# Zero-fill of the expert slots moved to SyncE during attention, token writes moved to ScalarE's queue with two buffers

**Trace summary.** One profiled execution on the slowest core, in us unless ns is written; L12 is line 12 of the kernel. 1 busy time (PEld: TensorE's weight loads), 2 busy tenths in 40 slices (PEclk: granted clock), 3 DMA queues, 4 the chain that ended last, 5 costly groups with the idle time before them and its releaser, 6 DMA issues.

```text
span 2534.4 us, 64610 instructions
## 1 busy us (share of the span) xinstructions
PE 2146.2 (85%) x19438; PEld 1778.7 (70%) x19439; DVE 1756.9 (69%) x4852; ACT 1059.5 (42%) x2481; POOL 1509.9 (60%) x1835
## 2 busy tenths in 40 slices
PE   4539999999999999999999999999995999999950
PEld 3427777777777777777777777777774888899950
DVE  3446787778777777777787777778774444455558
ACT  0004444444444444444444444444442545555530
POOL 0233666666666666666666666666664656566640
PEclk9769999999999999999999999999997999999985
DMA  7891000000000000000000000000004565411136
GB/s 168 201 192 42 16 16 16 20 12 12 13 15 18 14 12 12 12 11 16 9 9 11 11 13 12 9 11 10 11 14 149 166 186 156 141 39 32 32 78 194
DMA packets 182305, 133.69 MB, mean 53 GB/s; under 512 B 42986, under 2 KB 161413, under 8 KB 182276
## 3 DMA queue, kind: packets, MB, share of 16 engines
q10 hardware_dynamic: 89760, 62.00, 10.3%
q1 hardware_dynamic: 55908, 59.26, 7.8%
q0 software_dynamic: 36608, 12.07, 2.6%
HBM read 79.67 MB, written 68.51 MB: 58 GB/s over the span
## 4 chain that ended last, share of the span: by engine, by line
PE 58%; DVE 18%; issue 8%; POOL 4%; ACT 3%; DMA 3%; SPq 2%; ACTq 2%; DVEq 1%; POOLq 0%
PE ps L573 14%; PE ps L787 7%; PE ps L582 6%; PE ps L635 6%; PE ps L794 6%; PE ps L650 4%; PE ps L616 3%; PE ps L594 3%; ACT big L835 3%; PE ps L643 2%; PE ps L585 2%; DMA big<-slots_x 2%; DVE rc L1310 2%; DVE sums L1301 2%; POOL rs L1011 2%
## 5 line engine op out<-in xcount | busy, mean ns | idle before, releaser
L573 PE MATMUL ps<-qm,wide 128*82 128x164 f32 x4096 | 668.3, 306 | 13.7 <-DVE qm L1344 10.5
L573 PEld LDWEIGHTS ps<-qm,wide 128*82 128x82 f32 x4096 | 551.2, 152 | 37.3 <-issue 22.5
L835 ACT ACTIVATE big<-ps 82x656 f32<-82x656 f32 x512 | 364.7, 712 | 412.6 <-PE ps L573 408.0
L1224 DVE TENSOR_REDUCE mx<-ps 82x4 f32<-82x656 f32 x512 | 411.8, 835 | 61.0 <-PE ps L616 49.2
L1046 POOL DMA_INDIRECT slots_x<-x,scu x256 | 366.8, 1433 | 101.5 <-issue 101.5
L1098 POOL DMA_INDIRECT choice_y<-big,eu x228 | 264.2, 1159 | 187.6 <-DVE big L1485 86.0
L941 ACT ACTIVATE big<-ps,b1c 128x128 f32<-128x128 f32 x912 | 261.1, 368 | 243.7 <-PE ps L787 160.8
L1065 POOL TENSOR_TENSOR qk<-wide 128x656 f32<-128x656 f32 x64 | 143.5, 2242 | 273.8 <-DVE wide L1322 273.8
L787 PE MATMUL ps<-big,wide 128*128 128x128 f32 x1824 | 255.6, 284 | 20.2 <-ACT big L941 17.1
L787 PEld LDWEIGHTS ps<-big,wide 128*128 128x128 f32 x1824 | 230.4, 194 | 30.9 <-ACT big L941 27.0
L794 PE MATMUL ps<-wide,big 128*128 x1824 | 250.7, 281 | 0.3
(11 more groups left out here) (178 smaller groups left out, 3432.8 us busy)
## 6 DMA issues: line engine op xcount, KB each, us to landing
wide<-in_w SPq DMA_DIRECT2D x128, 256.0 KB
slots_x<-zeros ACTq DMA_DIRECT2D x4, 5289.0 KB, 54.3
big<-slots_x ACTq DMA_DIRECT2D x228, 64.5 KB
choice_y<-zeros ACTq DMA_DIRECT2D x32, 328.0 KB
store<-in_x SPq DMA_DIRECT2D x64, 108.0 KB
big<-choice_y ACTq DMA_DIRECT2D x16, 320.0 KB
wide<-choice_y ACTq DMA_DIRECT2D x16, 320.0 KB
slots_x<-x,scu POOLq DMA_INDIRECT x256, 3.7
```

Source lines behind the costliest of these rows:

```text
L573: ins = pe.matmul(bank(p, j, HALF, g * N, (g + 1) * N), keys[p][:, j, g, s * HALF:(s + 1) * HALF], qm[p][:, g, :], start=True, stop=True)
L835: act.activation(pT[p][:, s, 4 * half:4 * half + 4, :].rearrange("p (b g) n -> p b (g n)", b=2), R[p][0:HALF, 2 * half:2 * half + 2, 0:2 * ...
L1224: dve.tensor_reduce(mx[p][:, s, :].rearrange("p (g j r) -> p j g r", g=2, j=4)[:, b:b + 2, :, HD], R[p][0:HALF, b:b + 2, 0:2 * N].rearrang ...
```

**Old kernel.**

| what | value |
| --- | --- |
| time, median of 3 runs | 2530.44 us (2528.11 to 2534.95) |
| the profiled execution's own time | 2536.24 us |
| its span in the trace | 2534.4 us |
| busy share of the span: TensorE, VectorE, GpSimd, ScalarE | 85%, 69%, 60%, 42% |
| zeros for `slots_x`, four DMAs of ScalarE's queue | 5289 KB each, 54.3 us from issue to landing (median) |
| zeros for `slots_x`, rows past the 656th | 3612 KB, 26.7 us to landing |
| issue of that last DMA on ScalarE's queue | 29.75 us, from 146.85 us on |
| `h` of image 1 and, one pair later, of image 3 on VectorE | at 220.05 and 273.38 us |

**Reference program.**

```python
h = tok(x)                                       # (64, 36, 128): patch products, layer norm, * ln_g + ln_b
h = concatenate([h, txt], axis=1)                # (64, 164, 128)
h = h + attn(layernorm(h))                       # 8 heads, rope, softmax
# the block with the experts, on layernorm(h):
x1 = layernorm(x, ln1_g, ln1_b)
x = x + softmax(q @ k.T * dh ** -0.5) @ v @ wo
x2 = layernorm(x, ln2_g, ln2_b).reshape(B * S, H)
gate_v, gate_i = top_k(softmax(x2 @ wr), 2)
pos = ...                                        # how many choices of the same expert came before
keep = pos < C                                   # C = 656
buf = zeros((E, C, H)).at[gate_i.reshape(-1), minimum(pos, C - 1)].add(repeat(x2, 2, axis=0) * keep)
y = gelu(buf @ w1 + b1) @ w2 + b2                # per expert
out = x + (y[of each choice] * gate * keep).sum(over its two choices)
h = h + out
```

**Change tried.** The zeros no longer leave in the first stage on ScalarE's queue. SyncE writes them once all tokens are in DRAM: the 656 usable rows of each expert in four parts of 164 rows, two parts at a time, each part as two DMAs from 32 partitions with runs of 7052 bytes; between them it loads the next images, as before when `h` of the image before is done. The remaining rows follow after the fourth part. GpSimd's scatter of each of the first images waits for as many parts as images so far, instead of for all zeros. The tokens are kept in two buffers by turns, and ScalarE's queue writes them instead of GpSimd's. The semaphores of the deviations and inverse deviations (`ve_ready`, `rs_ready`) become one, `rs_step`, with the same waits; this part is left out below.

```diff
@@ -171,6 +171,7 @@
 
 
         store = sb("store", [128, 2 * B * H])
+        no_rows = store[96:128, 0:CAP * ROW // 48]
         resid = store[0:HALF, :].rearrange("p (t c) -> p t c", c=H)
         gate = sb("gate", [HALF, 2 * B * 2])
         weight = [t[:, :, :].rearrange("p t e -> p (t e)") for t in before]
@@ -190,7 +191,8 @@
         xT = [wide[:, 8 * N + i * 576:8 * N + (i + 1) * 576].rearrange("p (g c) -> p g c", g=2) for i in range(2)]
         tokT = early(0, [128, 2, 288])
         gpad = early(576, [128, GRP, 8, 8])
-        tok = early(1600, [2 * IMG, 8, H])
+        tok = [early(1600, [2 * IMG, 8, H]),
+               store[0:2 * IMG, 3 * 4608:3 * 4608 + 8 * H].rearrange("p (a b) -> p a b", a=8)]
         tok2 = early(2624, [2 * IMG, 8, H])
         tstat = early(3648, [2 * IMG, 8, 6])
         tmv = early(3696, [2 * IMG, 8, 2])
@@ -230,7 +232,10 @@
         tok_stat = sem("tok_stat")
         tok_step = sem("tok_step")
         tok_norm = sem("tok_norm")
-        tok_out = sem("tok_out")
+        tok_out = [sem(f"tok_out{i}") for i in range(2)]
+        no_rows_set = sem("no_rows_set")
+        part_in = [sem(f"part_in{i}") for i in range(2)]
+        parts_zeroed = sem("parts_zeroed")
 
         waits_passed = sem("waits_passed")
@@ -441,14 +445,49 @@
                 sp.dma_start(hin[p][:, 1, :], txt[image, HALF - IMG:TXT, :].rearrange("o n c -> (o n) c")
                              ).then_inc(hin_in[p], 16)
 
-            sp.wait_ge(tok_out, 16 + 16)
-            for p in range(2):
-                load_image(p, bass.ds(p, 1))
-            sp.wait_ge(tok_out, 16 * 4 + 16)
-            with sp.Fori(0, B // 2 - 1) as n:
+            def next_images(n):
                 for p in range(2):
                     sp.wait_ge(h_ready[p], c2(n, 0))
                     load_image(p, bass.ds(n * 2 + (2 + p), 1))
+
+            part = CAP // (B // GRP)
+            piece = part * ROW // 12
+
+            def zero_part(k):
+                rows = slots_x[0:SLOTS, :].rearrange("(q z s) h -> z q s h", z=2, s=STRIDE)[
+                    :, :, k * part:(k + 1) * part, :].rearrange("z q s h -> z q (s h)").rearrange("z q (c w) -> z q c w", w=piece)
+                for z in range(2):
+                    sp.dma_start(rows[z], no_rows[:, None, :].broadcast_to([32, 12, piece])).then_inc(part_in[k % 2], 16)
+
+            def part_landed(k):
+                sp.wait_ge(part_in[k % 2], 32 * (k // 2 + 1))
+                sp.sem_inc(parts_zeroed, 1)
+
+            sp.wait_ge(tok_out[0], 16 + 16)
+            for p in range(2):
+                load_image(p, bass.ds(p, 1))
+            for i in range(2):
+                sp.wait_ge(tok_out[i], 16 * 2 + 16)
+            sp.wait_ge(no_rows_set, 1)
+            zero_part(0)
+            zero_part(1)
+            next_images(0)
+            part_landed(0)
+            part_landed(1)
+            zero_part(2)
+            zero_part(3)
+            next_images(1)
+            part_landed(2)
+            part_landed(3)
+            sp.sem_inc(parts_zeroed, B)
+            rest = slots_x[0:SLOTS, :].rearrange("(q z s) h -> z q s h", z=2, s=STRIDE)[
+                :, :, CAP:STRIDE, :].rearrange("z q s h -> z q (s h)").rearrange("z q (c w) -> z q c w", c=12)
+            for z in range(2):
+                sp.dma_start(rest[z], no_rows[:, None, 0:(STRIDE - CAP) * ROW // 12].broadcast_to(
+                    [32, 12, (STRIDE - CAP) * ROW // 12])).then_inc(slots_zeroed, 16)
+            sp.dma_start(slots_x[SLOTS:SLOTS + 128, :], zeros[:, 0:ROW]).then_inc(slots_zeroed, 16)
+            with sp.Fori(2, B // 2 - 1) as n:
+                next_images(n)
 
 
             for p in range(2):
@@ -803,31 +842,38 @@
 
             for s in (emb_sb, tokT_sb, gelu_done,):
                 act.sem_inc(s, 1)
+            for s in tok_out:
+                act.sem_inc(s, 16)
             act.wait_ge(memset_done, 1)
             act.wait_ge(patch_consts_in, 16 * len(patch_consts))
 
-            with act.Fori(0, 2) as it:
-                for i in range(2):
-                    act.wait_ge(emb_ps, it * 2 + (i + 1) + 1)
-                    act.wait_ge(tokT_ps, it * 2 + i + 1)
-                    for j in range(NP):
-                        ins = act.activation(gpad[:, :, 1:7, 1 + j],
-                                             ps[:, 2 + j // 3, (j % 3) * ROWS:(j % 3 + 1) * ROWS].rearrange("p (b i) -> p b i", i=NP),
-                                             ACT.Identity)
-                    ins.then_inc(emb_sb, 1)
-
-                    part = CAP // (B // GRP)
-                    act.dma_start(slots_x[0:SLOTS, :].rearrange("(e s) h -> e s h", e=E)[
-                        :, bass.ds((it * 2 + i) * part, part), :].rearrange("e (s w) h -> e s (w h)", w=2),
-                        zeros[0:E, None, :].broadcast_to([E, part // 2, 2 * ROW])).then_inc(slots_zeroed, 16)
-                    act.wait_ge(tokT_ps, it * 2 + (i + 1) + 1)
-                    act.wait_ge(tok_ps, it * 2 + i + 1)
-                    act.activation(tokT[:, :, :], ps[:, 4:6, 0:288], ACT.Identity, bias=btok[:, 0:1]).then_inc(tokT_sb, 1)
-
-            act.dma_start(slots_x[SLOTS:SLOTS + 128, :], zeros[:, 0:ROW]).then_inc(slots_zeroed, 16)
-            act.dma_start(slots_x[0:SLOTS, :].rearrange("(e s) h -> e s h", e=E)[:, CAP:STRIDE, :].rearrange(
-                "e (s w) h -> e s (w h)", w=2), zeros[0:E, None, :].broadcast_to([E, (STRIDE - CAP) // 2, 2 * ROW])
-                ).then_inc(slots_zeroed, 16)
+            def write_tokens(m, i):
+                act.wait_ge(tok_step, m * 8 + (4 * i + 4))
+                act.dma_start(tokens[bass.ds((m * 2 + i) * GRP, GRP), :, :].rearrange("(q b) n c -> (b n) q c", b=2),
+                              tok[i][:, :, :]).then_inc(tok_out[i], 16)
+
+            def embed(m, i):
+                act.wait_ge(emb_ps, m * 2 + (i + 1) + 1)
+                act.wait_ge(tokT_ps, m * 2 + i + 1)
+                for j in range(NP):
+                    ins = act.activation(gpad[:, :, 1:7, 1 + j],
+                                         ps[:, 2 + j // 3, (j % 3) * ROWS:(j % 3 + 1) * ROWS].rearrange("p (b i) -> p b i", i=NP),
+                                         ACT.Identity)
+                ins.then_inc(emb_sb, 1)
+                act.wait_ge(tokT_ps, m * 2 + (i + 1) + 1)
+                act.wait_ge(tok_ps, m * 2 + i + 1)
+                act.activation(tokT[:, :, :], ps[:, 4:6, 0:288], ACT.Identity, bias=btok[:, 0:1]).then_inc(tokT_sb, 1)
+
+            last = B // GRP // 2 - 1
+            embed(0, 0)
+            with act.Fori(0, last) as m:
+                embed(m, 1)
+                write_tokens(m, 0)
+                embed(m + 1, 0)
+                write_tokens(m, 1)
+            embed(last, 1)
+            write_tokens(last, 0)
+            write_tokens(last, 1)
             act.wait_ge(consts_in, 16 * len(consts))
 
             def exponentials(p, a, n, s, half):
@@ -927,7 +973,7 @@
                 act.dma_start(ex[p][:, :], slots_x[bass.ds(at, 128), :]).then_inc(rows_in[p], 16)
 
             act.wait_ge(table_step, 13)
-            act.wait_ge(slots_zeroed, 16 * (B // GRP) + 32)
+            act.wait_ge(slots_zeroed, 48)
             for p in range(2):
                 act.wait_ge(scat_out[p], 64 * (B // 2))
             for p, at in enumerate(entries(act, row_u, 0, SLOTS)):
...
@@ -1039,7 +1087,7 @@
 
             def scatter(p, n):
                 pool.wait_ge(scu_ready[p], c1(n))
-                pool.wait_ge(slots_zeroed, 16 * (B // GRP) + 32)
+                pool.wait_ge(parts_zeroed, n * 2 + (p + 1))
                 settled(pool)
                 for t in range(2):
                     for k in range(2):
@@ -1149,12 +1197,12 @@
 
             def tokens_of(m, i, more=True):
                 dve.wait_ge(tok_ps, m * 2 + (i + 1) + 1)
-                dve.wait_ge(tok_out, m * 32 + (16 * i + 16))
-                dve.tensor_copy(tok[:, :, :].rearrange("p (g q) c -> p g (q c)", g=2), ps[0:2 * IMG, 6:8, :]
+                dve.wait_ge(tok_out[i], m * 16 + 16)
+                dve.tensor_copy(tok[i][:, :, :].rearrange("p (g q) c -> p g (q c)", g=2), ps[0:2 * IMG, 6:8, :]
                                 ).then_inc(tok_sb, 1)
                 dve.wait_ge(tok_sb, m * 2 + (i + 1) + 1)
                 for q in range(8):
-                    ins = dve.bn_stats(tstat[:, q, :], tok[:, q, :])
+                    ins = dve.bn_stats(tstat[:, q, :], tok[i][:, q, :])
                 ins.then_inc(tok_stat, 1)
                 dve.wait_ge(tok_stat, m * 2 + (i + 1))
                 settled(dve)
```

More of the change, by code:

```diff
@@ L242, in program @@
         stat_step = [sems(f"stat_step_{l}") for l in ln]
-        ve_ready = [sems(f"ve_ready_{l}") for l in ln]
-        rs_ready = [sems(f"rs_ready_{l}") for l in ln]
+        rs_step = [sems(f"rs_step_{l}") for l in ln]
         xh_ready = sems("xh_ready")
@@ L968, in _, with token_rows @@
             settled(pool)
```

(37 more changed lines are left out.)

**Outcome.** Change in run time: +1.2%.

The kernel took 2558.23 us (median of four runs, 2555.17 to 2561.5) against 2529.28 us before (2521.26 to 2534.95): a ratio of 1.0117, with a 95% interval of 1.0086 to 1.0148. It is slower by about 29 us, 1.2% of the time. The forecast of 2539 us is 19 too low, and the time lies 2 us above the range (2508 to 2556). The profiled execution took 2561.5 us and has a span of 2559.5 us, 25.1 more than the span before.

What follows compares the result with a forecast made beforehand. Until attention, the prediction saw a chain of patches and tokens on VectorE, TensorE and GpSimd, held up by transfers. Its terms, -32 + 26 + 13 + 2, gave 9 us longer: 2539 us, between 2508 and 2556.

Steps and rivals of the forecast that it cites:

- A gain of 32 us ahead of attention: Before attention: shorter waits for patches and the token write bring attention's first transpose from 177.61 to near 145, gaining 32 us.
- Its halves: Before attention: nearly all of the 14.46 us patch wait goes without early zeros; two token buffers save 17 us.
- A first stall of 26 us and a second of 13: Early attention: VectorE waits for images queued behind zeros, some 26 us first, then 13 more after the next two parts.
- 53 for the parts and 3 for the image: Early attention: two parts of zeros, 10.8 MB at 205 GB/s, take 53 us; the image queued behind needs 3.
- 2 us for the clearing of `choice_y` and a lower clock: Attention: clearing on the same DMA engines and a lower granted clock after the stalls cost 2 us together.
- The next image is queued behind the zeros: SyncE's queue in early attention: the image waits behind zeros ending near 200; VectorE wants it near 176.5, stalling some 26 us.
- Faster zeros as the way to the other side: Early attention: 7 KB runs move zeros at 300 GB/s, stalls shrink to 9 and 0, total 2508 us; faster 0.30.

**Why the prediction was too low.**

The main cause of the slowdown: VectorE, whose program is in order, waits twice in early attention for the next image, 25.36 and 17.24 us, because the zeros (10.8 MB in flight at a time, at about 200 GB/s) keep all DMA engines busy when the small image loads are wanted. Together with 7.7 us beside the waits, where TensorE's granted clock was 0.50, 49 us are lost there, which outweighs the 31.6 us by which attention now starts earlier. With the same zeros on the same queue, but never more than one part ahead of an image, the waits fell to 18.3 us and the kernel took 2525.99 us (0.9975 of before) in place of 2558.23.

The prediction had this mechanism. The step that failed is the price of the two stalls: 26 + 13 us, and 2 for what comes with them, were forecast, 41 in all; 49.2 were measured. It had no term for the experts' stage, which took 6.2 us longer in the profiled execution (below).

- **A gain of 32 us ahead of attention: right.** It measured 31.6. Its halves are not independent, though: with the new token path alone, and the zeros still on ScalarE's queue, the kernel took 2544.99 us (1.0045 of before), since ScalarE was held by its DMA issues until 183.19 us.
- **A first stall of 26 us and a second of 13: right in kind; the second was too small.** They measured 25.36 and 17.24. The term that was mis-sized is the second pair of parts with the image behind it: it was issued at 217.1 us, and VectorE had its image at 278.29. That is 61 us, where 53 for the parts and 3 for the image had been allowed. The zeros took 56 of them, to 272.9 us, and the image 5 more, in which 137 of its packets passed beside 190 of the clearing of `choice_y` and 241 of GpSimd's scatter; after the first pair of parts 120 image packets passed alone, and the image was there in 2 us. The clearing had been counted as a cost of its own, in the 2 us, and not as one that delays this image. No run took it away.
- **2 us for the clearing of `choice_y` and a lower clock: too small.** From `h` of image 0 to that of image 3 the kernel lost 49.2 us; the two waits, less the 1.08 us that the kernel before waits at the first of the places, are 41.5, so 7.7 lie beside the waits. TensorE's granted clock was 0.50 from 204 to 216 and from 279 to 292 us; before, it was 1.00 from 206 to 220 and from 259 to 274. TensorE had stood still for most of the stretches before (6.4 us busy of 30, and 6.1 of 23). The run with one part ahead of an image points to the clock as well: its waits were 1.51, 5.79, 0.23 and 10.72 us, the granted clock was at least 0.90 in the stretches read between 174 and 298 us, and only 0.2 us were lost beside the waits. No run changed the clock alone. The 8 us by which the 49.2 exceed the forecast, 6 in the experts' stage and 1 in the rest of attention explain most of the 19 us by which the forecast of 2539 was too low; the rest is about the difference between the profiled pair (25 us) and the medians (29).
- **"The next image is queued behind the zeros": true, but not what costs.** With the zeros on ScalarE's queue and the images alone on SyncE's, the waits were still 19.53 and 15.58 us and the kernel took 2560.85 us. From 188 to 196 us 28 image packets passed beside 226 packets of zeros, and once the zeros ended 100 passed in 3 us. In the trace these 28 come evenly, two in every 0.56 us, and a packet of zeros takes about as long (226 of them are 95.0% of 16 engines' 8 us, or 0.54 us each). So an image moves at one packet for one of zeros on each engine that it uses. With its text rows cut so that they spread over more engines, 142 rows passed in 10 us, and one was left when 13 runs of zeros were still to come; the kernel took 2557.04 us even so, and the four issues of these loads alone took 9.7 us. The Trainium skill, page "DMA: Bandwidth & Descriptors", section "Queues, rings and completion order", says that each DMA engine goes round-robin between the queues that have work for it, a packet at a time. The image packets moving among the zeros agree with it; that a packet is typically some 9 to 17 descriptors, as the Trainium skill says there, does not, for here a turn is one row of the image. By the Trainium skill, same page, section "Why a DMA increments its semaphore by 16 and not by 1", 82 rows are split over 2 engines only, the largest number up to 16 that divides 82; two packets in every 0.56 us, one on each of two engines, fit that.
- **Faster zeros as the way to the other side: it did not happen.** 300 GB/s had been allowed for runs of 7052 bytes, a figure that no run shows; they moved at 203, and runs of 2064 bytes at 199. Between 2 and 7 KB the run length does not set the rate. The Trainium skill, page "SBUF — State Buffer", section "Door 1: The DMA port swizzle", puts partitions 96 to 127 on 8 of the 16 ports; with the 435.2 GB/s that the Trainium skill, page "DMA: Bandwidth & Descriptors", section "Where 436 GB/s comes from", gives for sixteen ports, half would be 218, an estimate from the two pages. The measured 203 lies under it; no run varied the partitions.
- **What stays open.** 6.2 us of the profiled difference lie in the experts' stage, where the change does nothing. From the first to the last block's transpose it takes 505.1 us before and 511.2 after, but 503.9 to 508.2 in the six other kernels that were run, all with the same experts' stage. It looks like scatter between executions; no run tested it. How much of the second wait is the clearing of `choice_y`, and how much of the 7.7 us beside the waits is the lower clock, no run took apart.

**What to carry to other kernels.**

Background transfers are not free because their stage has idle DMA time on average: ask what small load is wanted while they are in flight, and how long the engine that waits for it can do without. Cut them into pieces that fit between two such loads; another queue alone did not help here (2560.85 us against 2558.23). A write that is moved to another engine's queue pays only if nothing else holds that engine: here ScalarE, held by the issues of the zeros, gave back what the second token buffer had won.

**What the runs showed of the hardware beyond that.**

Issues became long while the DMA engines were full, even on the other queue: SyncE's issue of 46 text rows took 0.25 us in the kernel before and 2.09 us while ScalarE's zeros were in flight, although nothing else was in SyncE's queue. And the issue of many runs held its engine: four DMAs of zeros with 384 runs each kept ScalarE for 6.99 us, the same bytes in 1312 runs each for 28.86 us.

A load on a queue of its own also started late. The image that SyncE asked for at 176.54 us, with zeros in flight on ScalarE's queue, moved its first packet at 184.9, 8 us later; in the kernel before, with no zeros in flight, one asked for at 206.58 us moved its first at 207.5.
